# Four visits in flight, and registers kept from selectors to additions, in a pass that sums edge weights and counts

### What does this kernel compute?

```python
ex = jnp.exp(logits - m[dst])
denom = jax.ops.segment_sum(ex, dst, num_segments=N)
alpha = ex / denom[dst]
out = jax.ops.segment_sum(alpha[:, :, None] * fs[src], dst, num_segments=N)
```

### Which lines change?

- `pick`, `sel` and `psC` get four buffers instead of two (`DEEP = 4`; `psC` then fills the whole of PSUM). The waits move with them: VectorE's selectors, ScalarE's second activation and TensorE now wait for the multiplication or addition four visits back. `fetched` stays at four buffers; its tiles are placed over lists and tiles of the earlier stages, which makes room for the others.
- VectorE keeps the group and the block number of each visit in flight in registers of its own. `place(v, j)` loads the group number from SBUF and computes the block as v - group; `make` and `add` use the registers. A visit has one load from SBUF instead of three.
- VectorE's queue is now `place(v+3)`, `add(v)`, `make(v+3)` in a loop of four visits (28 turns, and three visits behind them), with three visits made ahead. ScalarE's and TensorE's loops are four visits long (29 turns and two visits).
- `R.counts` is zeroed by VectorE, behind `s_side` and ahead of its wait for `s_rows`, instead of by GpSimd at the start of the stage.

```diff
@@ edge_softmax
             if summed:
                 nc.gpsimd.iota(numbers[:], [[1, TILES]], 0, 0, allow_small_or_imprecise_dtypes=True).then_inc(s_numbers, 1)
-                nc.gpsimd.memset(R.counts[:], 0).then_inc(s_blank, 1)
                 pool.wait_ge(s_blank, 1)
...
             dve.sem_inc(s_side, 1)
+            if summed:
+                nc.vector.memset(R.counts[:], 0).then_inc(s_blank, 1)
 
             dve.wait_ge(s_rows, 1)
@@ edge_sums
-        pick = [c.sb(f"pick{s}", [P, WIDE - fetches[s], ROWS], F16) for s in range(2)]
-        fetched = [c.sb(f"fetched{f}", [P, fetches[f % 2], ROWS], F16) for f in range(FETCHES)]
-        sel = c.sb("sel", [P, 2, WIDE, 3, NARROW], F16)
-        psC = [c.ps(f"psC{s}", [P, 2, BANK]) for s in range(2)]
+        pick = [c.sb(f"pick{j}", [P, WIDE - fetches[j % 2], ROWS], F16) for j in range(DEEP)]
+        fetched = [nc.alloc_sbuf_tensor_at(f"{name}_fetched{j}", [P, fetches[j % 2], ROWS], F16, offset=room + sum(fetches[i % 2] for i in range(j)) * ROWS * 2) for j in range(DEEP)]
+        sel = c.sb("sel", [P, DEEP, WIDE, 3, NARROW], F16)
+        psC = [c.ps(f"psC{j}", [P, 2, BANK]) for j in range(DEEP)]
...
         def loop(eng, one):
-            with eng.Fori(0, WIDE_VISITS // 2) as i:
-                for s in range(2):
-                    one(i, s)
+            with eng.Fori(0, WIDE_VISITS // DEEP) as i:
+                for j in range(DEEP):
+                    one(i * DEEP + j, j)
+            for j in range(WIDE_VISITS % DEEP):
+                one(WIDE_VISITS // DEEP * DEEP + j, j)
...
-            dve.sem_inc(s_mm, 2)
-            dve.sem_inc(s_add, 2)
-
-            def make(i, s):
-                v = i * 2 + s
-                grp = dve.value_load(R.wide_group[0:1, ds(v, 1)], min_val=0, max_val=WIDE_GROUPS - 1)
-                blk_ = dve.value_load(R.wide_block[0:1, ds(v, 1)], min_val=0, max_val=WIDE_BLOCKS - 1)
+            dve.sem_inc(s_mm, DEEP)
+            dve.sem_inc(s_add, DEEP)
+
+            groups, blocks = ([dve.alloc_register(f"{name}_{what}{j}") for j in range(DEEP)] for what in ("group", "block"))
+
+            def place(v, j):
+                dve.reg_load(groups[j], R.wide_group[0:1, ds(v, 1)])
+                dve.reg_mov(blocks[j], v - dve.snap(groups[j]))
+
+            def make(v, j):
+                grp = dve.snap(groups[j], min_val=0, max_val=WIDE_GROUPS - 1)
+                own_block = dve.snap(blocks[j], min_val=0, max_val=WIDE_BLOCKS - 1)
                 dve.wait_ge(s_mm, v + 1)
...
-            def add(i, s):
-                v = i * 2 + s
-                blk_ = dve.value_load(R.wide_block[0:1, ds(v, 1)], min_val=0, max_val=WIDE_BLOCKS - 1)
...
-                dve.wait_ge(s_mm, v + 3)
-                dve.wait_ge(s_add, v + 2)
...
+            def add(v, j):
+                own_block = dve.snap(blocks[j], min_val=0, max_val=WIDE_BLOCKS - 1)
...
+                dve.wait_ge(s_mm, v + 1 + DEEP)
+                dve.wait_ge(s_add, v + DEEP)
...
-            make(0, 0)
-            whole = WIDE_VISITS // 2 - 1
-            with dve.Fori(0, whole) as i:
-                make(i, 1)
-                add(i, 0)
-                make(i + 1, 0)
-                add(i, 1)
...
+            AHEAD = DEEP - 1
+            STEPS = WIDE_VISITS - AHEAD
+
+            def step(v, j):
+                ahead = (j + AHEAD) % DEEP
+                place(v + AHEAD, ahead)
+                add(v, j)
+                make(v + AHEAD, ahead)
+
+            for j in range(AHEAD):
+                place(j, j)
+                make(j, j)
+            with dve.Fori(0, STEPS // DEEP) as i:
+                for j in range(DEEP):
+                    step(i * DEEP + j, j)
```

More of the change, by code:

```diff
@@ L1067, in make @@
                 act.wait_ge(s_away, v + 1)
-                nc.scalar.activation(pick[s][:, 0, :], away[:], ACT.Relu, scale=-1.0, bias=one[:]).then_inc(s_pick, 1)
+                nc.scalar.activation(pick[j][:, 0, :], away[:], ACT.Relu, scale=-1.0, bias=one[:]).then_inc(s_pick, 1)
             act.sem_inc(s_pick, 1)
@@ L1093, in make @@
-                nc.vector.tensor_tensor(own, bcast(nodes[:, ds(blk_ * NARROW, NARROW)], 1, WIDE), bcast(R.dst[:, ds(grp * WIDE, WIDE)], 2, NARROW), ALU.is_equal).then_inc(s_eq, 1)
-                for k in range(1, WIDE - fetches[s]):
-                    nc.vector.tensor_scalar(pick[s][:, k, :], nodes[:], srcf[:, ds(grp * WIDE + k, 1)], None, ALU.is_equal)
+                own = sel[:, j, :, 2, :]
+                nc.vector.tensor_tensor(own, bcast(nodes[:, ds(own_block * NARROW, NARROW)], 1, WIDE), bcast(R.dst[:, ds(grp * WIDE, WIDE)], 2, NARROW), ALU.is_equal).then_inc(s_eq, 1)
@@ L1109, in add, with multiply @@
                 nc.vector.tensor_tensor(sums, sums, high, ALU.add).then_inc(s_add, 1)
-            make(0, 0)
-            whole = WIDE_VISITS // 2 - 1
-            with dve.Fori(0, whole) as i:
-                make(i, 1)
-                add(i, 0)
-                make(i + 1, 0)
-                add(i, 1)
[L1118 to L1121, removed]
+            AHEAD = DEEP - 1
[11 more added lines that the diff above has]
+                    step(i * DEEP + j, j)
+            for j in range(STEPS % DEEP):
+                step(STEPS // DEEP * DEEP + j, j)
+            for v in range(STEPS, WIDE_VISITS):
+                add(v, v % DEEP)
+            dve.wait_ge(s_add, WIDE_VISITS + DEEP)
         @block.tensor
         def _(pe):
-            def multiply(i, f):
-                v, s = i * FETCHES + f, f % 2
-                n = fetches[s]
+            def multiply(v, j):
+                n = fetches[j % 2]
                 pe.wait_ge(s_add, v + 1)
@@ L1130, in multiply @@
                 pe.wait_ge(s_pick, v + 2)
-                pe.wait_ge(s_fetched[f], i * 16 * n + 16 * n)
+                pe.wait_ge(s_fetched[j], (v - j) * 4 * n + 16 * n)
                 for b in range(NB):
-                    to = psC[s][:, b // BATCH, b % BATCH * 3 * NARROW:(b % BATCH + 1) * 3 * NARROW]
+                    to = psC[j][:, b // BATCH, b % BATCH * 3 * NARROW:(b % BATCH + 1) * 3 * NARROW]
                     for k in range(WIDE):
-                        own = pick[s][:, k, b * P:(b + 1) * P] if k < WIDE - n else fetched[f][:, k - WIDE + n, b * P:(b + 1) * P]
-                        last = nc.tensor.matmul(to, own, sel[:, s, k].rearrange("p k q -> p (k q)"), start=(k == 0), stop=(k == WIDE - 1))
+                        own = pick[j][:, k, b * P:(b + 1) * P] if k < WIDE - n else fetched[j][:, k - WIDE + n, b * P:(b + 1) * P]
+                        last = nc.tensor.matmul(to, own, sel[:, j, k].rearrange("p k q -> p (k q)"), start=(k == 0), stop=(k == WIDE - 1))
                 last.then_inc(s_mm, 1)
[L1139 to L1143, removed]
+            loop(pe, multiply)
 def mix_rows(nc, R, name, rows, width, acc, store, phi):
```

35 lines of the change are left out of this document (19 added, 16 removed).

### Where does the old version spend its time?

How to read it: one execution, slowest core, us unless ns; L and a number is a source line. 1 busy time by engine, 2 the same in 40 slices (tenths; PEclk the granted TensorE clock), 3 DMA queues, 4 the chain that set the end, 5 groups by cost and what they waited for, 6 DMA issues and landing times. The chain is left out here.

```text
span 4325.3 us, 75444 instructions
## 1 busy us (share of the span) xinstructions
PE 3666.5 (85%) x19099; PEld 2583.4 (60%) x19100; DVE 2326.4 (54%) x8085; ACT 1577.3 (36%) x4567; POOL 1349.0 (31%) x1363
## 2 busy tenths in 40 slices
PE   5979999289994879999365669897689987999999
PEld 3657777155552547777355555443356766887877
DVE  4469999868888339999666650840132223111010
ACT  0037777268885102222477740520120101111111
POOL 0146666167773027676344420200000000110100
PEclk9989999589997889999688889799799995999999
DMA  3268888178884339999344440014600006626251
GB/s 106 74 196 293 290 294 291 45 238 293 295 294 133 107 102 321 317 318 316 141 127 128 129 142 3 5 44 151 223 0 26 26 1 234 224 51 234 55 204 59
DMA packets 190433, 705.98 MB, mean 163 GB/s; under 512 B 30230, under 2 KB 53638, under 8 KB 189974
## 3 DMA queue, kind: packets, MB, share of 16 engines
q0 software_dynamic: 106288, 492.89, 35.3%
q1 hardware_dynamic: 80998, 208.22, 13.5%
q10 hardware_dynamic: 3072, 3.94, 0.3%
HBM read 772.05 MB, written 33.04 MB: 186 GB/s over the span
## 5 line engine op out<-in xcount | busy, mean ns | idle before, releaser
L708 PE MATMUL l_psZ<-X,ident 128*128 128x396 f32 (+3 forms) x2656 | 809.3, 427 | 1.8 <-DMA X<-fs,near_src 1.8
L644 POOL DMA_INDIRECT X<-fs,near_src x664 | 630.8, 950 | 340.4 <-DVE l_zr L676 180.4
L708 PEld LDWEIGHTS l_psZ<-X,ident 128*128 128x128 f32 x2656 | 498.4, 190 | 189.4 <-DMA X<-fs,near_src 3.7
L705 PE MATMUL l_psZ<-fd,l_spread 128*128 x1328 | 451.2, 421 | 49.0 <-ACT l_spread L621 49.0
L995 PE MATMUL a_psO<-a_g,a_sel 128*128 128x396 f32 (+1 forms) x1328 | 459.7, 505 | 11.5 <-DVE a_g L951 11.5
L1136 PE MATMUL a_psC<-a_sel,a_pick 128*128 128x96 f16 x2950 | 262.8, 229 | 189.6 <-DVE a_sel L1097 155.7
L978 ACT ACTIVATE a_g<-a_g,L 128x99 f32<-128x99 f32 x1328 | 373.9, 364 | 95.1 <-DMA a_g<-fs,pair_src 93.9
L933 POOL DMA_INDIRECT a_g<-fs,pair_src x332 | 355.8, 1072 | 127.1 <-issue 99.6
L995 PEld LDWEIGHTS a_psO<-a_g,a_sel 128*128 128x128 f32 x1328 | 238.3, 190 | 232.5 <-issue 72.7
L1136 PEld LDWEIGHTS a_psC<-a_sel,a_pick 128*128 128x128 f16 x2950 | 218.8, 111 | 206.3 <-issue 127.5
L2421 PEld LDWEIGHTS r_psH<-r_rowsT,ew_w 128*128 128x128 f32 x2916 | 331.8, 193 | 8.4 <-issue 1.5
(11 more groups left out here) (449 smaller groups left out, 5510.0 us busy)
## 6 DMA issues: line engine op xcount, KB each, us to landing
ew_w<-in_L_ffn_w SPq DMA_DIRECT2D x54, 3456.0 KB
l_dsts<-near_rows SPq DMA_DIRECT2D x166, 128.0 KB, 5.5
hw_w<-in_L_ffn_w SPq DMA_DIRECT2D x8, 2304.0 KB
disp<-in_L_ffn_w SPq DMA_DIRECT2D x8, 2304.0 KB
X<-fs,near_src POOLq DMA_INDIRECT x664, 5.2
H<-in_L_ffn_b SPq DMA_DIRECT2D x27, 384.0 KB, 3.5
X<-in_x SPq DMA_DIRECT2D x2, 3456.0 KB, 32.9
a_g<-fs,pair_src POOLq DMA_INDIRECT x332, 4.7
```

Source lines behind the costliest of these rows:

```text
L644: nc.gpsimd.indirect_dma_start(out=g[:, n % RING, :], out_offset=None, in_=fs, in_offset=bass.IndirectOffsetOnAxis(ap=R.near_src[:, n:n + ...
L705: nc.tensor.matmul(psZ[k][:, a, 0:half], spread[:, j // 4, k, :], R.fd[:, ds(b, 1), lo:hi].squeeze(1), start=True, stop=True)
L708: last = nc.tensor.matmul(psZ[k][:, a, 0:hi - lo], R.ident[:], g[:, j, lo:hi], start=False, stop=True, skip_group_check=True)
```

### How long did it take before?

| | us |
|---|---|
| median of 3 runs (4321.02 to 4322.87) | 4322.42 |
| the profiled execution | 4327.34 |
| its span | 4325.3 |
| edge softmax of the second layer and the setting up of the pass | about 2061 to 2112 |
| the pass: first matmul to the end of the last addition | 2117.3 to 2568.7 |

### Did it help?

The kernel now needs 2.5% less time.

The changed kernel takes 4217.49 us, the median of 8 runs (4211.32 to 4219.48), against 4324.18 for the kernel before (8 runs of the same comparison): a ratio of 0.9752 with a 95% interval of 0.9741 to 0.9762, 106.7 us less. The forecast was 104.8 less, 4217.6. Its profiled execution took 4218.1 us, with a span of 4216.2; the spans differ by 109.1, more than the medians, since the profiled execution of before was 3.2 us above its median and this one 0.6.

The account below looks back on a forecast made before the run. VectorE with its sequencer was taken as the bound, ScalarE's 2.95 us a visit afterwards. Pass -105.6, fetches and slow TensorE +1, counts -1.15, clock behind +1: -104.8 us, from a median of 4322.42 to 4217.6, range 4208 to 4242.

Parts of the forecast that it names:

- What bounds the kernel: In the pass from 2112 to 2569 us, VectorE with its sequencer's value loads is the bound, 3.83 us a visit.
- (a) Registers: VectorE in the pass: two of three loads go, with the 1.07 us before L1093; new period 2.68 us, up to 2.92.
- (b) Four in flight: In the pass `add` no longer waits for TensorE; ScalarE sets the end at 2.95 us a visit; pass minus 105.6 us.
- the 0.2 named among the signs: Sign for VectorE in the pass: some 0.2 us a visit before the first addition.
- (c) Counts: Stage ahead of the pass: 9.4 us back at L851, memset costs 8.25; sum minus 1.15, bounds minus 6.5 and plus 1.5.
- the word form: Counts memset on VectorE: if the zeros were issued as 32-bit words, the time would be 5.4 us less.
- 10.7 us on VectorE: Sign in the stage ahead: the counts memset's row stands at 10.7 us on VectorE.
- (d) The clock behind the pass: Row mixing after the pass may begin at 1.2 GHz: 0 to 5 us more, taken as 1.
- VectorE as the bound: Rival in the pass: VectorE's sequencer needs more for the moved registers than counted; 4235 or 4253 us; chance 0.18.
- TensorE at half the clock: Rival in the pass: TensorE bounds, mostly at 1.2 GHz, 3.26 us a visit, 4254 us; chance 0.06.
- waiting loop turns: Rival: VectorE's 28 longer loop turns wait for instructions; 3.7 us a turn undoes all, 4.1 gives 4333; chance 0.04.
- a memset go by bytes: Rival in the stage ahead: the counts memset on VectorE costs by bytes, 5.4 us, giving 4212; chance 0.07.

Follow-up runs that it names:

- experiment 7: The changed kernel with one value load, the block's, put back in `make`; 4216.0 us.
- experiment 9: The kernel of experiment 5 with 7 fetches by GpSimd in four visits instead of 6, VectorE making one tile less; 4176.4 us, ratio 0.9657.
- experiment 4: The changed kernel without ScalarE's first activation of each visit, so the first tile's one-hot matrices are left out; 4179.3 us.
- experiment 5: The changed kernel, complete, with ScalarE's two activations uncoupled and the tile `away` gone; 4180.9 us, ratio 0.9667.
- experiment 2: The changed kernel with its three value loads a visit restored and GpSimd's memset, so four buffers without the registers; 4307.4 us, ratio 0.9960.
- experiment 6: The changed kernel with the counts zeroed over 12799 16-bit elements and then one more, so not as 32-bit words; 4223.8 us.
- experiment 8: The changed kernel with two buffers, GpSimd's memset and without ScalarE's first activation of each visit (first tile's one-hot matrices left out); 4180.4 us.

### Why was the prediction right, and where it wasn't?

What bounds the kernel (VectorE with its value loads) and what decides afterwards (ScalarE) came as forecast; the steps that missed stand below. That the median came out within 0.2 us of the 4217.6 is luck: the stage ahead gave 4.3 us more than the sum had, the pass 1.1 less, the runs of before that it was compared with stood 1.8 us higher, and the rest is scatter.

- **What bounds the kernel.** Right. Registers alone take 101.2 of the 103.5 us, and the 60.2 us that the profile had put on TensorE went with the loads, as the prediction's reading of the two waits said.
- **(a) Registers.** Right: no idle time before `make` (1.2 us in all), and VectorE at 2.635 us a visit when nothing else holds it, forecast 2.68. The cover of 0.7 us behind L1109 showed itself in experiment 7. The gap before the additions behind one L1095, 0.42 in the sum, was 0.17 to 0.19 in experiment 9, and 0.49 once a loop turn; the turn stands there and not before `make`.
- **(b) Four in flight.** ScalarE's 2.95 us a visit is the term that carries the forecast; it measured 2.97. The pass came out at 354.2 us against 353.1 (457.7 less 104.6). But two statements of this step failed. It ascribed ScalarE's freedom from TensorE to the four buffers; two do as well, within 2.3 us. And it said that `add` would no longer wait for TensorE: it waits 46.2 us, more than before, since a VectorE of 2.64 us behind a ScalarE of 2.97 has to wait somewhere. That costs nothing. The first addition starts 0.15 to 0.23 us after the end of its matmuls. The gap before the additions is then 49.9 us, 0.42 a visit, not the 0.2 named among the signs.
- **(c) Counts.** The stall of L851 came back as forecast (22.0 us from the first transposes to the `sides` handover became 12.2). The memset's price, 10.75 us, is the term that was mis-sized, twice: the number of elements was halved by the word form, and the rate was taken from a MEMSET row, 0.84 ns, where 1.05 is what VectorE loses. 10.75 - 2.5 = 8.25 was in truth 4.3 (from the handover to L874, 2.49 us before and 6.78 after), and the sum for the stage -5.4 instead of -1.15, inside its bounds of -6.5 and +1.5. The word form was named there, and left out of the sum. The sign "10.7 us on VectorE" failed with it. Behind L874 the way to the first exponential is 10.4 us instead of 10.3, beside the casts.
- **(d) The clock behind the pass.** From 2463 to 2465 us the row mixing's granted clock was 0.50 (1.2 GHz), and from 2461.7 to 2472 it was 0.83, where it had been 1.00: from the last addition to the first copy of its result 14.2 us before and 15.9 after, +1.7, forecast +1. But that the change causes it isn't shown. The same stretch took 14.2 us in experiment 4 and 17.2 in experiment 5, whose passes have the same pace, and 15.8 us in experiment 2, nearly at the old pace. The rest of the span is 2.8 us shorter, in stages that the change doesn't touch, and within the scatter named above.
- **The rivals.** VectorE as the bound, TensorE at half the clock and waiting loop turns did not come. Nor does a memset go by bytes (experiment 6). For TensorE the sum had half of the slow case, 0.75 us; the clock was 1.00, which gave no more than that, as ScalarE decides.

### What carries over to other kernels?

Where an engine's first instruction of a loop body has an idle time that the profile ascribes to another engine, check whether that wait was already met by the instruction before it; if so, look at the sequencer's rows between them. A value load costs only what it has nothing to hide behind: keep one per body, put it where the engine still has work queued, and carry the rest in registers. The same holds for the loop's turn (experiment 8), and work taken from the engine is cover taken from both (experiment 9). More buffers are worth little when the chain that makes the data is what is late; time them apart from the rest, and see whether the memory buys more elsewhere, as here perhaps in taking a shared scratch tile out of a serial pair.

### What was not expected of the hardware?

- A memset's row on VectorE is shorter than its cost: 5.39 us of 6.81 for 6400 elements, 10.72 of 13.49 for 12799, with the missing time shown as idle in front of it.
- A memset of zeros declared over 12800 16-bit elements ran as 6400 of 32 bits on VectorE; the same on GpSimd ran as 12800 elements of 16 bits in 10.76 us.
- TensorE's granted clock was 1.00 from 2150 us on with visits 2.97 us apart or closer, and 0.85 to 0.88 at 3.7 to 3.8 us, with the same 40 matmuls a visit.
- Activations of ScalarE that don't wait for the one just before start 1.25 to 1.28 us apart at a length of 1.35; with a wait between them 1.46 to 1.49 at 1.36.
- VectorE's gap before its first addition at the loop's turn is the sequencer's, 0.49 us, though the profile puts it on TensorE; it vanishes behind two `tensor_scalar`.
